# Splitting the keys' loads and turning the sums earlier in a fused two-layer attention kernel

**Trace summary.** How to read it: one execution, slowest core, us unless ns; L and a number is a source line. 1 busy time by engine, 2 the same in 40 slices (tenths; PEclk the granted TensorE clock), 3 DMA queues, 4 the chain that set the end, 5 groups by cost and what they waited for, 6 DMA issues and landing times.

```text
span 1881.8 us, 34308 instructions
## 1 busy us (share of the span) xinstructions
PE 1676.1 (89%) x13867; PEld 1064.2 (57%) x13867; DVE 1074.5 (57%) x1902; ACT 715.3 (38%) x1126; POOL 335.4 (18%) x330
## 2 busy tenths in 40 slices
PE   1989999999899999999999758787878899999999
PEld 1446666666564777764555434444443565777764
DVE  4645555555556777744646325444443667777755
ACT  2432111221242667652213314444432422666631
POOL 0011111110231222210401101111100502222244
PEclk9989999999899999999999988999899999999999
DMA  5010111110212777751320242221101122777734
GB/s 199 1 48 17 48 33 33 33 47 2 90 39 108 274 297 279 277 188 60 101 66 23 65 104 72 63 67 55 57 23 48 74 96 85 293 292 277 273 115 141
DMA packets 72731, 209.99 MB, mean 112 GB/s; under 512 B 16281, under 2 KB 38361, under 8 KB 66457
## 3 DMA queue, kind: packets, MB, share of 16 engines
q1 hardware_dynamic: 48880, 158.25, 24.0%
q0 software_dynamic: 9280, 30.42, 5.2%
q10 hardware_dynamic: 14448, 19.55, 3.2%
HBM read 173.05 MB, written 30.51 MB: 108 GB/s over the span
## 4 chain that ended last, share of the span: by engine, by line
PE 68%; DVE 9%; ACT 8%; issue 8%; DMA 4%; ACTq 2%; SPq 1%; POOL 0%; DVEq 0%
PE psum L1954 42%; PE psum L2191 6%; PE psum L2381 4%; ACT work L1060 3%; PE psum L2326 3%; PE psum L2077 3%; DMA work<-in_w_expert 3%; PE psum L2062 2%; PE psum L2365 2%; PE psum L2236 2%; DVE big L1791 1%; DVE work L1862 1%; DVE work L1769 1%; DMA work<-in_ctxT 1%; PE psum L2088 1%
## 5 line engine op out<-in xcount | busy, mean ns | idle before, releaser
L1954 PE MATMUL psum<-big,work 128*128 128x256 f16 (+3 forms) x2880 | 261.3, 252 | 9.2 <-DVE big L1775 8.8
L1954 PEld LDWEIGHTS psum<-big,work 128*128 128x128 f16 (+1 forms) x2880 | 241.0, 106 | 37.1 <-issue 13.7
L1954 PE MATMUL psum<-nT_hi,work 128*128 128x400 f16 (+1 forms) x1088 | 209.9, 335 | 0.4 <-issue 0.4
L1954 PE MATMUL psum<-work,wproj 128*128 128x361 f16 x960 | 172.9, 340 | 6.5 <-issue 5.3
L1954 PE MATMUL psum<-wproj,work 128*128 128x512 f16 (+3 forms) x1152 | 163.2, 301 | 16.2 <-DVE wproj L1849 16.2
L1862 DVE TENSOR_REDUCE work<-psum 100x2 f32<-100x722 f32 x128 | 113.0, 904 | 100.7 <-PE psum L2326 99.4
L2191 PE MATMUL psum<-work,big 128*128 128x512 f16 (+3 forms) x663 | 149.4, 384 | 5.2 <-DVE x L1742 4.5
L1954 PEld LDWEIGHTS psum<-nT_hi,work 128*128 128x128 f16 (+1 forms) x1088 | 109.6, 101 | 76.2 <-issue 3.4
L2236 PE MATMUL psum<-work,big 128*128 128x512 f16 (+1 forms) x576 | 134.4, 379 | 19.9 <-DVE big L1784 19.8
L1954 PEld LDWEIGHTS psum<-work,wproj 128*128 128x128 f16 x960 | 98.4, 104 | 74.8 <-issue 14.5
L1954 PEld LDWEIGHTS psum<-wproj,work 128*128 128x128 f16 (+1 forms) x1152 | 96.1, 109 | 77.7 <-DVE wproj L1849 16.9
(11 more groups left out here) (222 smaller groups left out, 2599.9 us busy)
## 6 DMA issues: line engine op xcount, KB each, us to landing
wproj<-in_w_expert SPq DMA_DIRECT2D x20, 2176.0 KB, 8.3
work<-in_w_expert SPq DMA_DIRECT2D x20, 2176.0 KB, 9.0
work<-in_ctxT SPq DMA_DIRECT2D x32, 722.0 KB, 4.1
ys_d<-big ACTq DMA_DIRECT2D x24, 512.0 KB, 3.2
xn_d<-norm SPq DMA_DIRECT2D x26, 256.0 KB, 2.0
big<-in_w_attn SPq DMA_DIRECT2D x6, 1024.0 KB, 12.7
ys_d<-big ACTq DMA_DIRECT2D x16, 256.0 KB, 4.1
work<-kall_d SPq DMA_DIRECT2D x16, 200.2 KB
```

Of the source, the lines that this page charges most:

```text
L1954: ins = nc.tensor.matmul(dst, stationary(sh, k), moving(mh, k), start=n == 0, stop=n == total - 1)
```

**Timings so far.**

- median of 3 runs: 1884.06 us
- lowest to highest: 1883.1 to 1885.45 us
- the profiled execution, its span: 1883.68 us, 1881.8 us
- mean granted TensorE clock: 0.962
- busy: TensorE, weight load, VectorE, ScalarE, GpSimd: 89%, 57%, 57%, 38%, 18%
- second attention, roughly: 1055 to 1450 us of the span

**Reference program.**

```python
x = x + tanh(g_xattn[0]) * L0_xattn(layernorm(x), ctx, ctx, mask_f, ...)   # linear attention
x = x + tanh(g_ffn[0]) * L0_ffn(layernorm(x), ...)                         # top 2 of 8 experts, shared expert
x = x + tanh(g_xattn[1]) * L1_xattn(layernorm(x), ctx, ctx, mask_b, ...)   # the stage of the change
x = x + tanh(g_ffn[1]) * L1_ffn(layernorm(x), ...)

def L1_xattn(query, key, value, mask, Wq, Wk, Wv, Wo):
    Q = (query @ Wq).reshape(b, q_len, 4, 4, 32) / sqrt(32)
    K = (key @ Wk).reshape(b, kv_len, 4, 32)
    V = (value @ Wv).reshape(b, kv_len, 4, 32)
    scores = einsum('bqghd,bkgd->bghqk', Q, K) + m * rel
    w = softmax(where(mask, scores, neg), axis=-1)
    return einsum('bghqk,bkgd->bqghd', w, V).reshape(b, q_len, 512) @ Wo
```

**Patch.** The orders of the second attention's loop change on TensorE, VectorE and ScalarE: the turning of the sums moves ahead of the keys' product, the turning back ahead of the third maxima product; the ring's order follows. The keys' high parts are stored a second time, into rows 0 to 31 of kall_d. The load of k1 changes from rows 32 to 102 (71 rows) and rows 0 to 31 into rows 96 to 102 (7 rows, not behind the stores) and rows 0 to 95 (96 rows, behind both stores). The seven rows of the queries' image are loaded by seven transfers of one row each.

```diff
--- before.py
+++ after.py
@@ -111,9 +111,9 @@
 for _b in range(B):
     _next, _later, _last = ([_b + n] if 0 <= _b + n < B else [] for n in (1, 2, -1))
     RING += [("m", n, i) for n in _next for i in range(AHEAD, NPAIR)] + [("t", n, 0) for n in _next]
-    RING += [("m", n, i) for n in _later for i in range(2)] + [("o", n, 0) for n in _last]
-    RING += [("m", n, i) for n in _later for i in range(2, AHEAD - 1)] + [("c", n, 0) for n in _last]
-    RING += [("m", n, AHEAD - 1) for n in _later]
+    RING += [("m", n, 0) for n in _later] + [("o", n, 0) for n in _last]
+    RING += [("m", n, 1) for n in _later] + [("c", n, 0) for n in _last]
+    RING += [("m", n, i) for n in _later for i in range(2, AHEAD)]
 RING += [("o", B - 1, 0), ("c", B - 1, 0)]
 RING_AT = {unit: n for n, unit in enumerate(RING)}
 N_SET, N_IMAGE, N_SLOT, N_KEPT = 11, 13, 6, 4
@@ -708,11 +708,12 @@
                 def keys1(b):
                     sp.wait_ge(k_low, b + 1)
                     sp.dma_start(kall_d[b, KLO:AT_MASK].rearrange("(x c) n -> x (c n)", x=2).rearrange("x (p s) -> p x s", s=SK), kst[b % 2]).then_inc(k_stored, 16)
+                    sp.dma_start(kall_d[b, KHI:KLO].rearrange("c (g s) -> (c g) s", g=NG), kst[b % 2][:, 1, :]).then_inc(k_stored, 16)
                     if b >= N_KEPT:
                         sp.wait_ge(s_full, (b - N_KEPT + 1) * NG)
-                    sp.wait_ge(k_stored, 16 * (b + 1))
-                    sp.dma_start(k1[b % N_KEPT][KLO:AUG, :, 0:SK], kall_d[b, KLO:AUG].rearrange("r (g s) -> r g s", g=NG)).then_inc(k_loaded[b % N_KEPT], 16)
-                    sp.dma_start(k1[b % N_KEPT][KHI:KHI + HD, :, 0:SK], kall_d[b, KHI2:AT_MASK].rearrange("r (g s) -> r g s", g=NG)).then_inc(k_loaded[b % N_KEPT], 16)
+                    sp.dma_start(k1[b % N_KEPT][AT_MASK:AUG, :, 0:SK], kall_d[b, AT_MASK:AUG].rearrange("r (g s) -> r g s", g=NG)).then_inc(k_loaded[b % N_KEPT], 16)
+                    sp.wait_ge(k_stored, 32 * (b + 1))
+                    sp.dma_start(k1[b % N_KEPT][KHI:AT_MASK, :, 0:SK], kall_d[b, KHI:AT_MASK].rearrange("r (g s) -> r g s", g=NG)).then_inc(k_loaded[b % N_KEPT], 16)
 
                 def maxima(b):
                     sp.wait_ge(m_low, b + 1)
@@ -724,7 +725,8 @@
                 sp.wait_ge(const_set, N_SET)
                 plan["blk", 0, NBLK[0] - 1].written(sp, f"d{TT - 1}")
                 sp.wait_ge(stage_used, 7)
-                sp.dma_start(Q1[AT_MASK:AUG], qaug_d.rearrange("r (h t) -> r h t", h=NH)).then_inc(aug_loaded, 16)
+                for r in range(AUG - AT_MASK):
+                    sp.dma_start(Q1[AT_MASK + r:AT_MASK + r + 1], qaug_d[r:r + 1].rearrange("r (h t) -> r h t", h=NH)).then_inc(aug_loaded, 16)
                 keys1(0)
                 context1(2)
                 queries1(0)
@@ -1142,7 +1144,7 @@
                 def keys1(b):
                     act.wait_ge(k_full, b + 1)
                     if b >= 2:
-                        act.wait_ge(k_stored, 16 * (b - 1))
+                        act.wait_ge(k_stored, 32 * (b - 1))
                     nc.scalar.activation(kst[b % 2][:, 1, :], psum[:, (5, 5, 3)[min(b, 2)], 0:SK], ACT.Copy, scale=1.0 / WS).then_inc(k_hi, 1)
 
                 def values1(b):
@@ -1229,10 +1231,10 @@
                     if b + 3 < B:
                         keys1(b + 3)
                     exponents(b, 3)
+                    if b:
+                        columns1(b - 1)
                     if b + 3 < B:
                         values1(b + 3)
-                    if b:
-                        columns1(b - 1)
                 first_sums(B - 1)
                 columns1(B - 1)
             if stop >= 4:
@@ -1923,19 +1925,18 @@
                         maxima(b + 1)
                     if later:
                         largest(b + 2, 0)
+                    if b:
+                        quotient1(b - 1)
                     if b + 3 < B:
                         keys1(b + 3)
                     if later:
-                        largest(b + 2, 1)
-                    if b:
-                        quotient1(b - 1)
-                    if later:
-                        for i in range(2, AHEAD - 1):
+                        for i in range(1, 3):
                             largest(b + 2, i)
                     if b:
                         columns1(b - 1)
                     if later:
-                        largest(b + 2, AHEAD - 1)
+                        for i in range(3, AHEAD):
+                            largest(b + 2, i)
                 second_sums(B - 1)
                 quotient1(B - 1)
                 columns1(B - 1)
@@ -2299,7 +2300,7 @@
                     if n == 0:
                         plan["blk", 0, NBLK[0] - 1].free_after(pe, "d12")
                         pe.wait_ge(k_low, 2)
-                        pe.wait_ge(aug_loaded, 16)
+                        pe.wait_ge(aug_loaded, 16 * (AUG - AT_MASK))
                         return
                     if n == 1:
                         plan["blk", 0, NBLK[0] - 1].free_after(pe, "d11")
@@ -2412,22 +2413,21 @@
                     scores(b, 2)
                     if later:
                         largest(b + 2, 0)
+                    if b:
+                        turn_sums(b - 1)
                     if b + 3 < B:
                         keys1(b + 3)
-                    scores(b, 3)
                     if later:
                         largest(b + 2, 1)
+                    scores(b, 3)
                     if b:
-                        turn_sums(b - 1)
+                        turn_back(b - 1)
                     if later:
                         largest(b + 2, 2)
                     if b + 3 < B:
                         values1(b + 3)
                     if later:
                         largest(b + 2, 3)
-                    if b:
-                        turn_back(b - 1)
-                    if later:
                         largest(b + 2, 4)
                 for q in range(2):
                     weigh(B - 1, q)
```

**Predicted.** The prediction took TensorE as the busiest engine of the second attention, stopped once per batch by the load of k1. Its sum was 1884 - 45.5 - 17 - 18 + 10 = 1813.5 us, predicted as 1814 us, range 1796 to 1842.

**Outcome.** Run time went down by 4.6%.

The changed kernel takes 1797.26 us (median of 4 runs, 1794.0 to 1798.39) against 1883.58 us beside it: a ratio of 0.9539, 95% interval 0.9522 to 0.9555, 86 us faster. The span of the profiled execution falls from 1881.8 to 1792.2 us, 89.6 us. The forecast was 1814 us with a range of 1796 to 1842.

What follows compares the result with a forecast made beforehand.

Steps and rivals of the forecast that it cites:

- The rival: Second attention: stops come from the maxima rows or the ring, not the load; 0.5 us more per batch, 1892 us; slower 0.03.
- The load runs on about one engine: Second attention, load of k1: 71 rows, 205 KB, move at DMA share 0.08 of 16, 20 GB/s, estimated 10 us.
- The load lands some 8 us earlier and the stops fall away, minus 45.5 us: Second attention's batches: k1's load ends earlier, so TensorE's 13 stops before the first maxima product vanish, minus 45.5 us.
- The clock gives back 17 us: TensorE behind each of 13 stops: products no longer run at reduced clock, about 1.3 us each, minus 17 us.
- Minus 18 us at the start: Start of second attention: the keys' load no longer holds up the context's transfer, TensorE's 16.2 us wait; minus 18 us.
- 10 us of new waits for VectorE's maxima: Second attention: with denser work TensorE waits anew for VectorE's maxima, plus 10 us.
- The earlier turns are worth about nothing: Second attention: earlier turns fill TensorE while VectorE and ScalarE work, and themselves gain about nothing.

**Why the prediction was right, and which of its terms were off.**

**The cause.** The keys' image of the second attention, 103 rows, was loaded by one transfer of 71 rows and one of 32. The transfer of 71 rows ran at a share of 0.07 to 0.08 of the 16 DMA engines and about 20 GB/s, about 11 us for 205 KB. TensorE stood still 13 times ahead of the first product that reads this image, 45.5 us in all. With the 71 rows cut into 64 and 7, and nothing else changed, the kernel took 1796.05 us, a ratio of 0.954 (0.9509 to 0.9572), the same as the whole change with 0.9539 (0.9522 to 0.9555). With the whole change, but its 96 rows cut into 89 and 7, it took 1955.56 us; with them cut into 95 and 1, 1802.14 us (one run each). So the row count of one transfer is the main cause. The rival was that the stops come from the maxima's rows or from the order in which PSUM banks are handed on; it falls, since cutting that one transfer alone took the stops away.

**"The load runs on about one engine": right.** Share and rate went with the rows as follows: 71 or 89 rows, 0.07 to 0.08 and about 20 GB/s; 95 rows, 0.33 to 0.36 and 103 to 110 GB/s; 96 rows, up to 0.85 and 253 GB/s in a microsecond. I read this as 1, 5 and 16 engines, the largest number up to 16 that divides the rows: the shares are 1.1 to 1.3, 5.3 to 5.8 and up to 13.6 of 16, and the rates with five engines are five times those with one. The Trainium skill states this rule in "DMA: Bandwidth & Descriptors", section "Why a DMA increments its semaphore by 16 and not by 1": a DMA uses the largest k up to 16 that divides the slowest dimension of both access patterns. The traces of 71, 89 and 95 rows agree with it.

**"The load lands some 8 us earlier and the stops fall away, minus 45.5 us": right.** In the batches compared, the load ended about 15 us behind the issue of the keys' store before the change and 6.7 us behind it after. No such stop is left; TensorE's idle time in the loop fell by 46.2 us (66.3 to 20.1).

**"The clock gives back 17 us": right in kind, too small.** TensorE's busy time in the loop fell by 23.1 us (250.14 to 227.00) for the same 1639 products, while the granted clock rose from 0.90 to 0.97. I had counted 1.3 us a stop from the 4 us behind it; 23.1 / 13 is 1.8 us. Before the change the clock was at 0.50, its 1.2 GHz level, behind a stop, and products ran at that rate until it rose; in the kernel with 89 and 7 rows it was granted 0.59 and then 0.50 in two microseconds in which TensorE did nothing. The Trainium skill's "TensorE: Matmul & The Clock Gate", Part 1, section "What's actually happening", says the same of an idle array: it is at the 1.2 GHz level, and activity takes it to 2.4 GHz.

**"Minus 18 us at the start": right.** The start of the stage took 87.5 us and then 67.8 us, 19.7 us less. TensorE's longest wait there fell from 16.2 to 5.2 us, and one of 8.1 us ahead of it fell away: 19.1 us together. The context's load stood on the queue behind the keys' loads: the issue just ahead of it took 8.38 us (32 rows, behind the slow 71) and takes 0.60 us now (the 96 rows). The forecast had more of its 18 us in the first wait, of which 5.2 us stayed. In the kernel with only the 71 rows cut that wait was 5.9 us.

**"10 us of new waits for VectorE's maxima": wrong, the term that was mis-sized.** TensorE's waits for the maxima's reads in the second attention were 10.0 us before and 12.6 us after, 2.6 us more. Faster filling of the loop hardly made VectorE a limit: it was busy 146 of 316 us and is busy 146 of 247 us. These 7 us and the clock's 6 us are most of the 16.7 us by which the forecast of 1814 us lay above the measured 1797.26 us. Both terms missed to the same side.

**"The earlier turns are worth about nothing": right with the fast load only.** The turns are TensorE's transposes of the sums. The changed transfers alone, with the old order, gave 1799.51 us, 0.9556 (0.9529 to 0.9582), not distinguishable from the whole. But the new order alone, on the slow load, made the kernel slower: 1903.36 us, 1.0095 (1.0072 to 1.0117), stops of 59.2 in place of 45.5 us. There the turn had come between the landing of one keys' load and the keys' product from which the next load starts. The trace shows that sequence, about 1.92 us of turning at half clock ahead of the product, which starts 1.70 us later than before; in 13 batches that is an estimated 22 us. That this alone is the 19 us was not tried.

**What stays open.** Whether the second store and the early fixed rows give or take a few microseconds: the kernel without them (1796.05 us) and the one with them (1797.26 us) do not differ beyond their noise.

**What to carry to other kernels.**

Where an engine waits for a transfer, read the DMA share while it runs: here 0.07 to 0.08 was a transfer on about one engine, and cutting its rows at a multiple of 16 (71 into 64 and 7) was worth 4.6% of this kernel. Look at the issue behind it too: a long issue of a small transfer (7.39 us for 32 rows) was the slow one ahead of it on the same queue. And before work is moved forward, ask whether it lands on the loop from one load to the next: the same reordering cost 19 us with the slow load and nothing measurable with the fast one.

**What the runs showed of the hardware.**

- At a DMA share of about one engine the keys' rows moved at about 20 GB/s (71 and 89 rows), at one of about five at 103 to 110 GB/s (95 rows).
- A transfer on about one engine held up the issue of the next transfer on its queue: 7.39 us for the 32 rows behind the 71, 0.59 us behind 64 and 7; 10.96 us for both issues of the kernel with 89 and 7 rows, 0.60 us for the 96 rows alone.
- One row less in a transfer, 95 for 96, brought the rate in its busiest microsecond down from 253 to 110 GB/s but brought no stop back. That kernel's 1802.14 us, of a single run, lies 4.9 us above the changed kernel's median; its wait at the stage's start was 11.0 in place of 5.2 us, which covers that difference.
